# A gated feed-forward layer on one core: silu kept in PSUM, and split weights stored once and loaded for the second pair of batches

## The chip, the cores and the metric

The kernel runs on one core of a Trainium2 chip. The metric is the device time of one execution in microseconds. Three runs of the kernel before took 1659.5, 1660.83 and 1667.77 us; the median is 1660.83 us. TensorE multiplies matrices into PSUM; VectorE, ScalarE and GpSimd work on tiles (GpSimd on SBUF alone here); SyncE issues most DMAs.

## The reference

Four layers over x [4, 512, 512] in fp32. Each mixes x with a bidirectional decaying sum over time (WKV) and adds a feed-forward part: two with quantised weights, one mixture of experts, and at last a gated one. The change touches only that last one:

```python
x = fwht(x * SU_ug) / SCALE
x_up = x @ W_up.T * (Wscale_ug[:INTER] * SCALE)        # 512 -> 2048
x_gate = x @ W_gate.T * (Wscale_ug[INTER:] * SCALE)
x = jax.nn.silu(x_gate) * x_up
x = fwht(x * SU_dp) / SCALE
x = x @ W_down.T * (Wscale_dp * SCALE)                 # 2048 -> 512
```

## The kernel before

Layers 0 to 2 take the first 1078 us or so and are the same in both kernels. The function `gated_ffn` is layer 3. The batches are worked in two pairs: (0, 1), then (2, 3). For each pair the 2048 hidden channels go by in eight chunks of 256, so there are N = 16 chunks, n = 0 to 15, and chunk n and chunk n + 8 use the same weights. A chunk has two tiles of 128 channels, t = 0 and 1.

To keep the precision of fp32, each operand is split into a high part (a copy to fp32r) and a low part (the difference), and a product is three matmuls: high x high, high x low, low x high. On top of that chunks 1 to 15 use Winograd's form of a 2x2 block product: seven products (`p6`, `p1`, `p5`, `p7`, `p3`, `p2`, `p4`) in place of eight give gate and up for both batches of the pair. It needs sums of weight blocks (`mix`, on GpSimd, into the raw weights) and of inputs (`sum_of`: T1 to T4). `group(n, t)` issues the seven products of a tile, 42 matmuls; `down(n, b, o)` is the second projection for batch b and output tile o, six matmuls, so 48 per chunk.

Per tile and chunk:

- SyncE: `load_gate_up(n, t)` loads the raw weights, two DMAs of 256 KB (L1557), when the low part of the chunk before is made; `load_down(n)`.
- GpSimd: `mix(n, t)`, four operations (L2718 to L2723); `low(n, t)`, four (L2712, L2713); `low_h`, the low part of the hidden tile (L2733); `low_down` (L2728).
- ScalarE: `high(n, t)`, the high parts of the weights (L2569); `silu` (L2593); `seed`, a copy of p6 (L2600); `high_h` (L2606); `high_down` (L2577).
- VectorE: the sums `second_sum`, `fourth_sum`, `later_up` (L2991), `later_gate`, `sooner_up`; `hidden(n, b, t)` = gate x up (L2958); `add`, which scales the result of `down` and adds it to x (L2966).

For batch 1 of a pair (b = 1) `later_gate` writes the gate to SBUF (`u4`) and silu works there; for b = 0 silu reads PSUM bank 1 and writes an SBUF tile. `hidden` then multiplies two SBUF tiles. `h0` and `h1` are its events.

The order on each engine is written out by hand; every engine takes its queue in order. Chunks 7 and 15 are "swapped": both groups of the chunk come first, then the `down` of the chunk before. So at the change of pairs TensorE runs group(7,0), group(7,1), down(6), group(8,0), down(7), group(8,1), group(9,0), down(8) and so on. There the inputs of the second pair replace those of the first: ScalarE makes their high parts as each product of group(7,1) frees them (`high_of_last`), the low parts are made on VectorE (`low_of`: T2, B11, T1, T3) and on GpSimd (`low_of_on_pool`: B22, B21, T4). During chunks 2 to 7 the inputs of the second pair are prepared in between: gathers (GpSimd), `weigh_second`, `residual`, `z` (which needs a ratio, 1 MB, loaded by SyncE at L1616), `inner`, `outer` (VectorE). wh and wl, the high and low weights, have one buffer for each t.

## Time and profile before

| | us |
|---|---|
| median of three runs | 1660.83 |
| profiled execution | 1657.86 |
| its span | 1656.1 |
| TensorE busy | 1426.2 |
| VectorE busy | 1294.1 |
| ScalarE busy | 1046.7 |
| GpSimd busy | 728.4 |

The profile is of one execution. Times are from the start of its span. A row of the timeline has the start, the duration, the engine with its line and operation, what it writes and reads, how many instructions, and in brackets how long the engine stood idle before and what it waited for. Matmuls overlap in their records (about 0.39 us each, issued every 0.23 us), so counts over a stretch say more than busy time. The chain of waits goes back from the last instruction to whatever released each step.

### The profile page before, as it was taken

To read this page: it belongs to the slowest core of one execution; us is meant where nothing else is said; L and a number is where in the kernel's file an instruction comes from. 1 tells how busy PE (TensorE), PEld (TensorE's weight loads), DVE (VectorE), ACT (ScalarE), POOL (GpSimd) and SP (SyncE) were. 2 spreads that over 40 slices of the span, in tenths; PEclk is the share of its full clock that TensorE was granted. 3 is DMA by queue.
4 is the path that set the end of the run, shared out by engine and by line. 5 is a ranking of instruction groups with operands and counts; after the bars stand their busy time and mean duration, and the time that the engine had idled before them with its cause. 6 is when DMAs were issued, how large, how long until landed. Compare 5 with 4: busy or idle time off the path is not lost.

```text
span 1656.1 us, 19349 instructions
## 1 busy us (share of the span) xinstructions
PE 1426.2 (86%) x5976; PEld 890.1 (54%) x5976; DVE 1294.1 (78%) x1868; ACT 1046.7 (63%) x1390; POOL 728.4 (44%) x711
## 2 busy tenths in 40 slices
PE   5666579999886799997779999869899997999999
PEld 2222234444442456664644444446677765888887
DVE  7899679999997899995777787977668765555555
ACT  5766499999995789996338787844344533233231
POOL 0000133554431222220035454455988789777763
PEclk9999799999997899999779999979999999999999
DMA  7866641211204998884935445450232110311111
GB/s 287 280 204 209 241 159 64 77 64 65 75 21 129 256 234 208 210 191 119 347 115 187 153 161 165 165 191 31 97 102 77 65 45 24 123 48 55 52 38 51
DMA packets 115736, 222.93 MB, mean 135 GB/s; under 512 B 12532, under 2 KB 29428, under 8 KB 112948
## 3 DMA queue, kind: packets, MB, share of 16 engines
q1 hardware_dynamic: 100740, 186.31, 32.7%
q0 software_dynamic: 14896, 35.40, 9.8%
q8 instruction: 50, 0.82, 0.2%
q14 instruction: 50, 0.41, 0.1%
HBM read 152.71 MB, written 52.17 MB: 124 GB/s over the span
## 4 chain that ended last, share of the span: by engine, by line
PE 40%; POOL 4%; DVE 4%; issue 2%; DMA 1%; ACT 1%; DVEq 0%; ACTq 0%; POOLq 0%
PE ffn_psum L2817 15%; PE ffn_psum L2894 9%; PE moe_psum L2033 8%; PE moe_psum L2054 4%; PE moe_psum L2021 1%; PE ffn_psum L1733 1%; DMA rows_of_z<-moe_zrow 1%; POOL ffn_wl L2712 1%; PE ffn_psum L2836 1%; PE moe_psum L2044 0%; POOL ffn_wl L2713 0%; PE moe_psum L1972 0%; POOL ffn_hl L2733 0%; POOL zlo L1790 0%; DVE ffn_h L2958 0%
## 5 line engine op out<-in xcount | busy, mean ns | idle before, releaser
L2817 PE MATMUL ffn_psum<-zhi,ffn_wh 128*128 128x512 f32 x420 | 167.4, 399 | 7.8 <-DVE ffn_h L2991 6.2
L2817 PE MATMUL ffn_psum<-zhi,ffn_wl 128*128 128x512 f32 x420 | 166.2, 396 | 0.0
L2817 PE MATMUL ffn_psum<-zlo,ffn_wh 128*128 128x512 f32 x420 | 166.2, 396 | 0.0
L2966 DVE SCALAR_TENSOR_TENSOR x<-ffn_psum,ffn_out_scale,x 128x512 f32<-128x512 f32 x128 | 94.9, 748 | 58.9 <-PE ffn_psum L2894 58.6
L973 POOL TENSOR_SCALAR l_rr<-l_ss 128x1 f32<-128x1 f32 x32 | 16.8, 526 | 265.5 <-ACT l_junk L885 201.2
L2894 PE MATMUL ffn_psum<-ffn_hh,ffn_down_h 128*128 128x512 f32 x240 | 100.1, 417 | 16.2 <-DVE x L2966 12.1
L2894 PE MATMUL ffn_psum<-ffn_hl,ffn_down_h 128*128 128x512 f32 x240 | 95.3, 397 | 0.0
L2894 PE MATMUL ffn_psum<-ffn_hh,ffn_down_l 128*128 128x512 f32 x240 | 95.3, 397 | 0.0
L2817 PEld LDWEIGHTS ffn_psum<-zhi,ffn_wh 128*128 128x128 f32 x420 | 79.3, 189 | 28.8 <-DVE ffn_h L2991 7.1
L2733 POOL TENSOR_TENSOR ffn_hl<-ffn_h,ffn_hh 128x512 fp32r<-128x512 f32 x48 | 67.6, 1415 | 58.6 <-ACT ffn_hh L2606 57.4
L2712 POOL TENSOR_TENSOR ffn_wl<-up_front,ffn_wh 128x512 fp32r<-128x512 f32 x60 | 85.0, 1417 | 18.7 <-ACT ffn_wh L2569 18.7
L2817 PEld LDWEIGHTS ffn_psum<-zhi,ffn_wl 128*128 128x128 f32 x420 | 79.4, 189 | 18.7
L2817 PEld LDWEIGHTS ffn_psum<-zlo,ffn_wh 128*128 128x128 f32 x420 | 79.4, 189 | 18.3 <-issue 0.2
L2593 ACT ACTIVATE up_front<-up_front,ffn_gate_scale 128x512 f32<-128x512 f32 x30 | 21.8, 726 | 105.0 <-DVE up_front L2984 105.0
L333 POOL TENSOR_TENSOR wkv_k<-wkv_eu,wkv_k 128x512 f32<-128x512 f32 x32 | 51.9, 1622 | 76.3 <-ACT wkv_eu L323 76.3
L2248 POOL DMA_INDIRECT moe_zt<-rows_of_z,rt_token_list x39 | 39.9, 1023 | 102.4 <-DVE rt_token_list L2357 80.9
L2600 ACT ACTIVATE up_front<-ffn_psum 128x512 f32<-128x512 f32 x30 | 17.9, 598 | 94.6 <-PE ffn_psum L2817 81.7
L2033 PE MATMUL moe_psum<-up_front,moe_zc 128*128 x156 | 74.8, 603 | 0.0
L2054 PE MATMUL moe_psum<-moe_down,moe_hc 128*128 x156 | 72.2, 593 | 1.9 <-ACT moe_hc L2163 1.9
L2033 PE MATMUL moe_psum<-moe_up_back,moe_zc 128*128 x156 | 73.3, 592 | 0.0
L2569 ACT ACTIVATE ffn_wh<-up_front 128x1024 fp32r<-128x1024 f32 (+1 forms) x64 | 55.8, 923 | 24.4 <-POOL up_front L2723 16.8
L2713 POOL TENSOR_TENSOR ffn_wl<-up_front,ffn_wh 128x512 fp32r<-128x512 f32 (+1 forms) x60 | 68.4, 1139 | 0.0
(416 smaller groups left out, 4277.7 us busy)
## 6 DMA issues: line engine op xcount, KB each, us to landing
wkv_k<-in_fside SPq DMA_DIRECT2D x64, 256.0 KB, 4.8
ratio<-wkv_fn SPq DMA_DIRECT2D x64, 256.0 KB, 3.2
up_front<-in_gated SPq DMA_DIRECT2D x64, 256.0 KB, 2.8
wkv_ek<-exp_k SPq DMA_DIRECT2D x48, 256.0 KB, 3.0
wkv_ekv<-exp_k_times_v SPq DMA_DIRECT2D x48, 256.0 KB, 3.8
expert_out<-moe_eo SPq DMA_DIRECT2D x39, 256.0 KB, 2.2
up_front<-down_full SPq DMA_DIRECT2D x16, 512.0 KB, 3.7
x<-in_x SPq DMA_DIRECT2D x4, 1024.0 KB, 7.0
```

Source lines behind the costliest of these rows:

```text
L333: eng.tensor_tensor(self.k[p][:, :], self.eu[p][:, :], self.k[p][:, :], ALU.mult).then_inc(*self.E("euv").inc)
L2033: last = eng.matmul(p_gu[j % 2][:, :], zc[j % ZCS][:, k * P:(k + 1) * P], up[k][:, ds(columns[j], WCOL)], start=k == 0, stop=k == CT - 1)
L2054: last = eng.matmul(p_eo[j % 2][:, :], hc[j % 2][:, k * P:(k + 1) * P], down_w[:, ds(columns[j] + k * EXPERTS * CH, CH)], start=k == 0, st ...
L2248: eng.indirect_dma_start(zt[j % ZTS][:, :], None, d["z_rows"], at).then_inc(*block_in[j % ZTS].inc)
L2569: eng.activation(wh[t][:, at], start.raw[t][:, at], ACT.Copy).then_inc(*w_hi[t].inc)
L2593: eng.activation(into, src, ACT.Silu, scale=gate_s[:, n % NCHUNK, t:t + 1]).then_inc(*E("silu").inc)
L2712: eng.tensor_tensor(wl[t][:, sooner], start.raw[t][:, sooner], wh[t][:, sooner].bitcast(F32), ALU.subtract)
L2713: eng.tensor_tensor(wl[t][:, rest], start.raw[t][:, rest], wh[t][:, rest].bitcast(F32), ALU.subtract).then_inc(*w_lo[t].inc)
L2733: eng.tensor_tensor(hl[b][t], hf[b][t], hh[b][t].bitcast(F32), ALU.subtract).then_inc(*E(f"hl{b}").inc)
L2817: done = eng.matmul(bank, part[t][:, rows], of_z[:, z, cols], start=first and n == 0, stop=n == 5, skip_group_check=not first)
L2894: last = eng.matmul(banks[4 + j % DOWN_BANKS], w[:, rows], h[b][t], start=k == 0, stop=k == 3 * HT - 1)
L2966: eng.scalar_tensor_tensor(x, banks[4 + j % DOWN_BANKS], out_s[:, o:o + 1], x, ALU.mult, ALU.add).then_inc(*E("x").inc)
```

## The change

- `silu` works in place in PSUM: for b = 1 `later_gate` leaves its sum in the group's first bank and silu overwrites it there; for b = 0 it overwrites bank 1. `hidden` reads the gate from that bank and the other factor from SBUF.
- `group` takes the products in the order p6, p5, p1, and waits for `h1` before p5 and `h0` before p1, where it had waited for the silu and the sum.
- `keep(n, t)`: after the raw weights of the next chunk are asked for, SyncE stores wh and wl of chunks 1 to 7 to a DRAM tensor, 2 x 896 KB per tile. `high(n, t)` waits for the store of the chunk before. In chunks 9 to 15 `load_gate_up` waits for p4 of the tile one chunk earlier and loads both back; `high`, `low` and `mix` of these chunks are gone.
- At the change of pairs: ScalarE takes T1 before B11, makes `high_h(7, 1, *)` in chunk 7 and `high(8, 1)` after the seed of chunk 8. GpSimd makes `mix(8, 1)` before the low parts of the inputs and `low(8, 1)` after `low_h(7, 1, *)`. VectorE makes its four low parts in halves, T2 after `hidden`, the others behind the first six adds.
- The ratio's four events become two.

```diff
+def low_half(self, eng, kind, half):
+    at = slice(half * TIME, (half + 1) * TIME)
...
+    done = eng.tensor_tensor(self.zl[:, kind, at], self.whole[kind][:, at], self.zh[:, kind, at].bitcast(F32), ALU.subtract)
...
 def load_gate_up(n, t):
+    if n > NCHUNK:
+        eng.wait_ge(*part_done("p4", of(n - 1, t)))
+        for half, w in enumerate((wh, wl)):
+            eng.dma_start(w[t].bitcast(F32), rows_kept(n, t)[:, half * RAW:(half + 1) * RAW]).then_inc(*start.raw_in[t].inc)
+        return
     eng.wait_ge(*w_lo[t].at(2 * n - 1))
     start.load_gate_up(eng, n, t)
+    if n >= 2:
+        keep(n - 1, t)
+
+def keep(n, t):
+    for half, w in enumerate((wh, wl)):
+        eng.dma_start(rows_kept(n, t)[:, half * RAW:(half + 1) * RAW], w[t].bitcast(F32)).then_inc(*kept[t].inc)
...
 def high(n, t):
+    if n > NCHUNK:
+        return
+    if n >= 2:
+        eng.wait_ge(*kept[t].at(2 * (n - 1) - 1))
...
 def silu(n, b, t):
     if b:
         eng.wait_ge(*sum_done("c12", of(n, t)))
-        into, src = u4, u4
+        bank = banks[first_bank(of(n, t))]
     else:
         eng.wait_ge(*part_done("p2", of(n, t)))
-        eng.wait_ge(*E(f"hl{b}").at(2 * (n - 1) + t))
-        into, src = hf[b][t], banks[1]
-    eng.activation(into, src, ACT.Silu, scale=gate_s[:, n % NCHUNK, t:t + 1]).then_inc(*E("silu").inc)
+        bank = banks[1]
+    eng.activation(bank, bank, ACT.Silu, scale=gate_s[:, n % NCHUNK, t:t + 1]).then_inc(*E("silu").inc)
...
                 if n == NCHUNK:
-                    high_h(n - 1, 1, 0)
                     seed(n, 0)
-                    high_h(n - 1, 1, 1)
+                    high(n, 1)
                     high_down(n - 1)
...
                     high_of_last(T2, "p6")
+                    high_of_last(T1, "p5")
+                    high_of_last(B11, "p1")
                     silu(n, 1, 1)
-                    high_of_last(B11, "p1")
-                    high_of_last(T1, "p5")
...
-                    high(n + 1, 1)
                     high_h(n, 0, 0)
                     high_h(n, 0, 1)
+                    high_h(n, 1, 0)
+                    high_h(n, 1, 1)
...
                     low_h(n - 1, 1, 0)
                     low_h(n - 1, 1, 1)
+                    low(n, 1)
+                    mix(n + 1, 0)
                     low_down(n - 1)
...
                     low(n + 1, 0)
+                    mix(n + 1, 1)
                     for kind in ON_POOL:
                         inp.low_of_on_pool(eng, kind)
-                    mix(n + 1, 1)
-                    low(n + 1, 1)
                     low_h(n, 0, 0)
                     low_h(n, 0, 1)
-                    mix(n + 2, 0)
...
                 product(near, t, S2, T2).then_inc(*E("part").inc)
                 if g:
-                    eng.wait_ge(*silu_done((g - 1) // 2 + 1, 0, (g - 1) % 2))
+                    eng.wait_ge(*E("h1").at(2 * ((g - 1) // 2 + 1) + (g - 1) % 2))
+                renewed(T1)
+                product(far, t, S1, T1).then_inc(*E("part").inc)
+                if g:
+                    eng.wait_ge(*E("h0").at(2 * ((g - 1) // 2 + 1) + (g - 1) % 2))
                 renewed(B11)
                 product(banks[1], t, A11, B11).then_inc(*E("part").inc)
-                if g:
-                    eng.wait_ge(*sum_done("c12", g - 1))
-                renewed(T1)
-                product(far, t, S1, T1).then_inc(*E("part").inc)
...
-                up, gate = (hf[1][t], u4) if b else (u2, hf[0][t])
-                eng.scalar_tensor_tensor(hf[b][t], up, up_s[:, n % NCHUNK, t:t + 1], gate, ALU.mult, ALU.mult).then_inc(*E(f"h{b}").inc)
+                if b:
+                    up, gate = hf[1][t], banks[first_bank(of(n, t))]
+                else:
+                    up, gate = u2, banks[1]
+                    eng.wait_ge(*E("hl0").at(2 * (n - 1) + t))
+                eng.scalar_tensor_tensor(hf[b][t], gate, up_s[:, n % NCHUNK, t:t + 1], up, ALU.mult, ALU.mult).then_inc(*E(f"h{b}").inc)
...
-                eng.tensor_tensor(u4, banks[first_bank(g)], u4, ALU.add).then_inc(*E("sum").inc)
+                eng.tensor_tensor(banks[first_bank(g)], banks[first_bank(g)], u4, ALU.add).then_inc(*E("sum").inc)
...
-                        inp.low_of(eng, 1, T2)
-                        inp.low_of(eng, 1, B11)
                     hidden(n, 1, t)
                     sooner_up(n, t)
                     hidden(n, 0, t)
+                    if n == SWAPPED[0] and t == 1:
+                        inp.low_half(eng, T2, 0)
+                        inp.low_half(eng, T2, 1)
...
-                                if n == SWAPPED[0] and b == 0 and o in (0, 2):
-                                    inp.low_of(eng, 1, T1 if o == 0 else T3)
+                                if n == SWAPPED[0] and CT * b + o < 6:
+                                    inp.low_half(eng, (T1, B11, T3)[(CT * b + o) // 2], o % 2)
```

## Rows read from the trace of the kernel before

**Rows 1.** The page, part 1: busy time and share of the span.

```profile
PE 1426.2 (86%) x5976; PEld 890.1 (54%) x5976; DVE 1294.1 (78%) x1868; ACT 1046.7 (63%) x1390; POOL 728.4 (44%) x711
```

**Rows 2.** Busy time by stretches: stretch, length, engines, granted clock, DMA share, GB/s.

```profile
1180.00:1235.00 55.00, 47.97 (x204) 37.56 (x203) 39.60 (x41) 16.71 (x24) 48.61 (x45) 0.94 0.32 102
1235.00:1268.00 33.00, 31.49 (x136) 24.78 (x135) 27.61 (x31) 15.19 (x21) 31.38 (x29) 1.00 0.36 118
...
1340.00:1405.00 65.00, 53.59 (x219) 41.08 (x217) 35.82 (x39) 26.05 (x36) 60.87 (x50) 0.95 0.07 25
...
1448.00:1478.00 30.00, 30.00 (x131) 24.32 (x130) 16.32 (x22) 10.54 (x15) 23.02 (x22) 1.00 0.15 53
```

**Rows 3.** The chain of waits in the second pair: start, us, what.

```profile
1417.23 19.52 PE ffn_psum L2817 x84
1436.75 11.16 PE ffn_psum L2894 x48
```

**Rows 4.** Timelines, 1180 to 1202, then one stretch, then the chain.

```profile
1180.97 6.86 DVE L2958 SCALAR_TENSOR_TENSOR ffn_h<-ffn_h,ffn_up_scale,up_front 128x512 f32<-128x512 f32 x1 [0.86 <-ACT up_front L2593]
1188.47 4.16 DVE L2958 SCALAR_TENSOR_TENSOR up_front<-up_front,ffn_up_scale 128x512 f32<-128x512 f32 x1
...
1185.92 1.28 POOL L2712 TENSOR_TENSOR ffn_wl<-up_front,ffn_wh 128x512 fp32r<-128x512 f32 x1
...
1193.34 0.79 PE L2894 MATMUL ffn_psum<-ffn_hh,ffn_down_h 128*128 128x512 f32 x1 [5.36 <-DVE x L2966]
...
1193.30:1197.00 3.70, 3.66 (x9) 2.88 (x10) 2.00 (x3) 0.63 (x1) 2.87 (x3) 0.50 0.73 240
...
1202.28 16.74 PE ffn_psum L2817 x72
```

**Rows 5.** Two lines of VectorE: count, ns min/median/max, first and last start.

```profile
L2958 DVE SCALAR_TENSOR_TENSOR ffn_h<-ffn_h,ffn_up_scale,up_front x30: 737/980/6860, 1155.9 to 1629.4; 128x512 f32<-128x512 f32 x30
...
L2966 DVE SCALAR_TENSOR_TENSOR x<-ffn_psum,ffn_out_scale,x x128: 733/751/753, 1144.7 to 1652.9; 128x512 f32<-128x512 f32 x128
```

**Rows 6.** Timelines of VectorE and TensorE in chunk 4.

```profile
1256.81 1.78 DVE L2958 SCALAR_TENSOR_TENSOR ffn_h<-ffn_h,ffn_up_scale,up_front 128x512 f32<-128x512 f32 x1
...
1259.22 1.06 DVE L2958 SCALAR_TENSOR_TENSOR up_front<-up_front,ffn_up_scale 128x512 f32<-128x512 f32 x1
...
1261.00 0.50 PE L2894 MATMUL ffn_psum<-ffn_hh,ffn_down_h 128*128 128x512 f32 x1 [1.51 <-DVE x L2966]
```

**Rows 7.** Timelines of GpSimd and TensorE at the change of pairs.

```profile
1352.05 1.74 POOL L1767 TENSOR_TENSOR up_front<-in_g 128x512 f32<-128x512 f32 x1
...
1390.41 1.30 POOL L2712 TENSOR_TENSOR ffn_wl<-up_front,ffn_wh 128x512 fp32r<-128x512 f32 x1 [1.25 <-ACT ffn_wh L2569]
...
1397.34 0.73 POOL L2718 TENSOR_TENSOR up_front<-up_front 128x256 f32<-128x256 f32 x1
...
1403.99 1.75 POOL L2729 TENSOR_TENSOR ffn_down_l<-up_front,ffn_down_h 128x512 fp32r<-128x512 f32 x1
...
1378.77 0.50 PE L2894 MATMUL ffn_psum<-ffn_hh,ffn_down_h 128*128 128x512 f32 x1 [2.65 <-DVE x L2966]
...
1402.45 0.79 PE L2817 MATMUL ffn_psum<-zhi,ffn_wh 128*128 128x512 f32 x1 [6.21 <-DVE ffn_h L2991]
```

**Rows 8.** VectorE between two adjacent groups; the silu's row on the page.

```profile
1425.86 1.39 DVE L2958 SCALAR_TENSOR_TENSOR ffn_h<-ffn_h,ffn_up_scale,up_front 128x512 f32<-128x512 f32 x1 [0.86 <-ACT up_front L2593]
...
1427.89 0.75 DVE L2958 SCALAR_TENSOR_TENSOR ffn_h<-up_front,ffn_up_scale,ffn_h 128x512 f32<-128x512 f32 x1
...
L2593 ACT ACTIVATE up_front<-up_front,ffn_gate_scale 128x512 f32<-128x512 f32 x30 | 21.8, 726 | 105.0 <-DVE up_front L2984 105.0
```

**Rows 9.** Ratio issue and first use; DMA GB/s in 40 slices of 1404:1424.

```profile
1235.43 0.38 SPq L1616 DMA_DIRECT2D up_front<-ratio  x1
...
1243.10 2.75 DVE L1698 SCALAR_TENSOR_TENSOR in_g<-in_g,in_su,up_front 128x512 f32<-128x512 f32 x2
...
GB/s 0 0 0 0 0 66 246 336 279 373 291 377 111 53 0 0 98 279 307 328 385 397 406 393 414 402 402 402 381 209 406 37 16 0 0 0 0 0 0 0
```

More of the change, by code:

```diff
@@ L37 @@
 SUMS_AS_MADE = (T1, T2, T3, T4)
-FIRST_RENEWED, RENEWED, ON_POOL = (T2, T1, T4, T3), (T2, B11, T1, T3, B22, B21, T4), (B22, B21, T4)
+FIRST_RENEWED, RENEWED, ON_POOL = (T2, T1, T4, T3), (T2, T1, B11, T3, B22, B21, T4), (B22, B21, T4)
 RAW = 7 * BLOCK
@@ L1577, in __init__ @@
         self.y, self.g = [start.y, y1], [g0, g1]
-        self.ratio_in = [core.event(f"in3_ratio{b}", 16) for b in range(BATCH)]
+        self.ratio_in = [core.event(f"in3_ratio{b}", 16) for b in range(2)]
         self.e = {}
@@ L1615, in load_ratio @@
             eng.wait_ge(*self.E("cols_of_y").at(CT * i + CT - 1))
-        eng.dma_start(self.ratio_of(i).rearrange("p (k t) -> p k t", k=CT), ratio[:, :, i * TIME:(i + 1) * TIME]).then_inc(*self.ratio_in[i].inc)
+        eng.dma_start(self.ratio_of(i).rearrange("p (k t) -> p k t", k=CT), ratio[:, :, i * TIME:(i + 1) * TIME]).then_inc(*self.ratio_in[i % 2].inc)
     def gather(self, eng, i, tiles=range(TPB)):
@@ L1695, in z @@
         if k == 0:
-            eng.wait_ge(*self.ratio_in[i].at(0))
+            eng.wait_ge(*self.ratio_in[i % 2].at(i // 2))
         eng.wait_ge(*self.E("gate").at(n))
@@ L1786, in low_of @@
         eng.tensor_tensor(self.zl[:, kind, :], self.whole[kind], self.zh[:, kind, :].bitcast(F32), ALU.subtract).then_inc(*self.E("low").inc)
+    def low_half(self, eng, kind, half):
+        at = slice(half * TIME, (half + 1) * TIME)
+        if half == 0:
+            eng.wait_ge(*self.E("high").at(self.nth(1, kind)))
+        done = eng.tensor_tensor(self.zl[:, kind, at], self.whole[kind][:, at], self.zh[:, kind, at].bitcast(F32), ALU.subtract)
+        if half:
+            done.then_inc(*self.E("low").inc)
     def low_of_on_pool(self, eng, kind):
@@ L2481, in gated_ffn @@
     DOWN_BANKS = 3
-    PARTS, SUMS = ("p6", "p1", "p5", "p7", "p3", "p2", "p4"), ("u2", "u4", "c22", "c12", "c21")
+    PARTS, SUMS = ("p6", "p5", "p1", "p7", "p3", "p2", "p4"), ("u2", "u4", "c22", "c12", "c21")
     of = lambda n, t: 2 * (n - 1) + t
@@ L2490, in gated_ffn @@
     down_hi, down_lo = E("down_hi"), E("down_lo")
+    kept = [core.event(f"ffn3_kept{t}", 16) for t in range(HT)]
     with ExitStack() as s:
@@ L2521, in _, with rows_kept @@
         def _(eng):
+            def rows_kept(n, t):
+                return d["kept_weights"][ds(((n % NCHUNK - 1) * HT + t) * P, P), :]
             def load_gate_up(n, t):
+                if n > NCHUNK:
[3 more added lines that the diff above has]
+                    return
                 eng.wait_ge(*w_lo[t].at(2 * n - 1))
                 start.load_gate_up(eng, n, t)
+                if n >= 2:
[3 more added lines that the diff above has]
+                    eng.dma_start(rows_kept(n, t)[:, half * RAW:(half + 1) * RAW], w[t].bitcast(F32)).then_inc(*kept[t].inc)
             def load_down(n):
@@ L2707, in low @@
             def low(n, t):
+                if n > NCHUNK:
+                    return
                 for piece, at in enumerate(pieces(n)):
@@ L2715, in mix @@
             def mix(n, t):
+                if n > NCHUNK:
+                    return
                 slot = lambda k: start.raw[t][:, k * BLOCK:(k + 1) * BLOCK]
@@ L2846, in renewed @@
                         eng.wait_ge(*inp.low_done(n // NCHUNK, kind))
-                eng.wait_ge(*w_lo[t].at(2 * n))
+                eng.wait_ge(*(w_lo[t].at(2 * n) if n <= NCHUNK else start.raw_in[t].at(2 * n + 1)))
                 if g == 0:
@@ L3056, in _ @@
                         inp.outer(eng, 2, (2, 3))
-                    if n == SWAPPED[0] and t == 1:
-                        inp.low_of(eng, 1, T2)
-                        inp.low_of(eng, 1, B11)
                     hidden(n, 1, t)
@@ L3097, in build @@
         down_mid, down_full = (nc.dram_tensor(n, [FF3, CH], F32).ap() for n in ("down3_mid", "down3_full"))
+        kept_weights = nc.dram_tensor("kept_weights", [(NCHUNK - 1) * HT * P, 2 * RAW], F32).ap()
         z_rows = nc.dram_tensor("rows_of_z", [TOK, CH], F32).ap()
@@ L3100, in build @@
         ek, ekv = (nc.dram_tensor(n, [P, CT * TOK], F32).ap() for n in ("exp_k", "exp_k_times_v"))
-        d = dict(d, down3=down_full, out=out, ek=ek, ekv=ekv, z_rows=z_rows, expert_out=expert_out)
+        d = dict(d, down3=down_full, out=out, ek=ek, ekv=ekv, z_rows=z_rows, expert_out=expert_out, kept_weights=kept_weights)
         sb = lambda n, shape, dt=F32: core.sb(ctx, n, shape, dt)
```

3 lines of the change are left out of this document (2 added, 1 removed).

## Prediction

> **What bounds the kernel now.** I read the page's busy shares first [rows 1]: TensorE is busy 86% of the span, so any gain is time in which TensorE stands still. The table by stretches [rows 2] says where that is. In layer 3 a 128x512 matmul is issued every 0.2325 us: a group of 42 and a `down` of 48 follow each other in 9.76 and 11.16 us in the chain [rows 3]. Dividing the counts in [rows 2] by that: in 1448 to 1478, 131 matmuls need 30.5 us of 30, so TensorE never stops. In 1180 to 1235, 204 need 47.4 of 55 us (7.6 lost), in 1235 to 1268 1.4, in 1340 to 1405, 219 need 50.9 of 65 (14.1 lost). The second pair of batches (chunks 8 to 15, after about 1406) is thus at TensorE's own rate and can't be gained on. What the change can win lies before it, in some 27 us lost between 1180 and 1406.
>
> Two mechanisms make these losses. **First, VectorE's `hidden`.** At 1180.97 it took 6.86 us and at 1188.47 4.16 us, while GpSimd's subtractions ran at their usual 1.28 us [rows 4]; `down` then waited 5.36 us for VectorE's `add`, and after that idle stretch the granted clock was 0.50, the 1.2 GHz level, for nine matmuls in 3.7 us [rows 4], 0.41 us each. `hidden` has both tensors in SBUF and ranges from 737 to 6860 ns (30 in the row shown). `add`, the same operation with one of them in PSUM, lies between 733 and 753 ns in all 128 cases [rows 5], many of them beside GpSimd's work. **Second, GpSimd's queue at the change of pairs**: from 1342 to 1405.7 the chain is nearly all GpSimd, and TensorE waits 2.65 and 6.21 us in it [rows 7].
>
> **The change part by part.**
>
> (1) *Silu stays in its PSUM bank.* Each `hidden` then has one SBUF input, the form of `add`, so I price it at 0.75 us. Between 1180 and 1200 that removes the 6.86 and the 4.16. `down(1)` could run from 1183.52 for 48 x 0.2325 = 11.16 us to 1194.7; it ended at 1202.28 in the chain [rows 4]: **7.6 us**. The GpSimd results it needs next are there (`low(2,1)` had ended at 1188.4). At 1256.81 `hidden` took 1.78 and its partner 1.06 us, before a TensorE wait of 1.51 us [rows 6]: 1.03 + 0.31 = 1.3 us; the pattern stands twice (again in chunk 6, before a wait as long): **2.6 us**. ScalarE's silu now writes PSUM instead of SBUF. No row has that; the silu from SBUF to SBUF takes 0.726 us [rows 8], and I bound the new one by half of that less and half more (0.36 us each way). It ends 1.1 us before anything waits (next part), so I take 0.
>
> The Trainium skill, "SBUF — State Buffer", section "Who interferes with whom", says that a VectorE instruction with two SBUF inputs contends with a GpSimd instruction that reads SBUF, that one with a single SBUF input does not, and that the loser is blocked for one whole instruction. On the first two points the rows agree. By the third, `hidden` at 1180.97 could have lost no more than the 1.3 us of one GpSimd instruction, and the first term would be about 2 x 1.3 = 2.6 us instead of 7.6. The row shows 6.86 us over five GpSimd instructions, so the measurement decides and the term stays.
>
> (2) *New order in `group`: T2, T1, B11.* The bank of the gate sum is now free only at `h1`, and bank 1 only at `h0`, where before the sum and the silu were enough. Queued behind these waits is all of TensorE. Between two adjacent groups in the second pair the old `hidden` for b = 1 ended at 1427.25 and that for b = 0 at 1428.64 [rows 8]; the earlier group ended at 1426.99 (1417.23 + 9.76), so p5 is wanted at 1428.38 and p1 at 1429.78: covers of 1.1 and 1.1 us, and (1) adds 0.6 more. Cost 0. `second_sum` moves 1.4 us later and `fourth_sum` to about 1432.6, before p7's sum at 1432.66 needs it. If the cover goes, each microsecond is paid at each pair of adjacent groups.
>
> (3) *Stores of 14 x 1.835 MB* (2 x 128 x 1792 x 4 bytes each) in the first pair. The nearest stores are the eight `out` sends, which with the loads around them moved 0.38 to 0.41 MB per us at their densest [rows 9]; one pair of stores is then 4.6 us of the queues (7.3 us at the 0.25 of their emptier slices). They wait on nothing that an engine needs, and `high(n,t)`, which now waits for them, comes 11 us or more after `low`. What they can delay is what lies behind them on SP's queue: the raw weights (wanted 8 us or more later), and the ratio of batch 2, issued at 1235.43 and used by VectorE at 1243.10 [rows 9]. GpSimd gets ahead by less than TensorE (its queue is 88% busy there [rows 2]), so two stores of 1.8 MB, 1 MB of loads and 1 MB of gathers stand some 6 us closer to it: 6.7 MB at 0.4 is 16.8 us from about 1220, landing near 1237 where `z` would ask at about 1234.5. `z` holds back `hidden`, and that TensorE by (2). Bounds 0 and 5 us; I take **2 us lost**, the difference of those times less the little cover.
>
> (4) *The change of pairs.* GpSimd loses `mix(9,0)`, four operations from 1397.34 to 1400.3 [rows 7]: 3.0 us. `high(8,1)` now follows the seed instead of holding it up and GpSimd no longer waits 1.25 us for it [rows 7]. Four operations before 1364 took 1.72 to 1.76 us instead of 1.30 beside a two-SBUF `hidden`, with two more pairs after it: about 1.8 + 1.4 = 3.2 us. Sum 7.4, so `low_down(7)`, which ended at 1405.74, ends near 1398.3. VectorE's low parts are cut into halves between the adds; so `down(6)` is held up less than the 2.65 us, and group(8,0) starts near 1383 instead of 1387.3 and ends near 1393 (its last product waits for `low_h(7,1,0)`, now ahead of `low(8,1)`, near 1391). The next to be late is then `low_down(7)` itself: `down(7)` starts at 1398.3 instead of 1405.83, 7.5 us. TensorE will have stood about 5 us, and by the nine slow matmuls of [rows 4] that costs 9 x 0.18 = 1.6 us in `down(7)`, which the old run paid ahead of it, in p4; I subtract 1.5: **6.0 us** (3.5 to 8).
>
> (5) *Second pair.* Weights come ready: no `high`, `low`, `mix`. These 4.5 + 3 us of GpSimd per tile are hidden now, so their removal gives 0. The loads may start only when p4 of the same tile one chunk earlier is done, and must be there 11.16 + 9.76 = 20.9 us later. At 0.4 MB per us 1.835 MB takes 4.6 us, at 0.25 7.3 us: hidden by a whole `down` and a group. The exception is load(15,1), since groups 15,0 and 15,1 are adjacent: 9.76 us. Landing at 7 to 9 us, cost 0, up to 4. load_down(9) stands behind eight output sends: 4.4 MB, about 14 us; ScalarE's silu behind it is wanted at 19. Cost 0.
>
> Sum: 7.6 + 2.6 - 2 + 6.0 = 14.2 us. The profiled execution took 1657.86 us (span 1656.1 and 1.8 around it), so 1643.7; the median of the runs shown is 3 us above it at 1660.83, which gives 1646.6. I take the middle of the two, **1645**.
>
> **The rivals.** *A, the blocking moves.* VectorE keeps operations with two SBUF inputs (`weigh_second`, `z`, `inner`, the low halves); with all of it shifted by 8 us, one of them may fall where GpSimd runs eight subtractions in a row, as `hidden` did. The price is that row's: 6 us, so 1651. For it: these took up to 1.8 us each beside GpSimd; against: none of them came near 6.86. The Trainium skill, "SBUF — State Buffer", same section, says that issue order decides who is blocked, which is this rival. *B, the stores crowd SP's queue* more than (3) says, at both ratios and for the raw weights: the 5 us bound instead of 2, and as much again at n = 5: 1653. For it: no spare at 1235; against: 9 us between load and ratio at n = 6. *C, slower: the loads bind the second pair.* It decides at 1.835 MB in 20.9 us, 88 GB/s. Were they to run at 75 GB/s, each of 14 would be 3.6 us late: 50 us, so 1695. Against it: 0.38 MB per us and more in [rows 9]. *D, the second SBUF input is not what held `hidden` for 6.86 us*, as no GpSimd instruction is that long. If only the long hold has another cause and stays, some 5 us of (1) are gone, 1650; if every `hidden` stays as it is, only (4)'s queue order remains, 4 us, with (3) against it: 1659. Against it: `add`'s 128 cases [rows 5]. By the one-instruction rule quoted under (1) it is the first of these two.
>
> **How the numbers follow.** Forecast 0.62, A 0.16, B 0.12, C 0.04, D 0.06. From terms (1), (3) and (4) at their better ends the time is 1637; A and B reach 1653, and together 1657. Range 1636 to 1657. The bound of 0.5% (8.3 us, about what a measurement of this kernel can tell from no change) lies at 1652.5. Faster: forecast, most of A, a little of B, 0.78. Same: the rest of A and B, and D, 0.17. Slower: C and the worst of B, 0.05.
>
> **What would show it.** All `hidden` at 0.75 us; no TensorE wait above 2 us between 1180 and 1340; `z` of batch 2 waiting for its ratio or not; `down(7)` starting some 15 us earlier than 1405.83 (8.2 from before 1340 and 7.5 in the change of pairs), with `low_down` as what it waited for; from there 30.7 us per chunk. A group in the second pair that waits for a load, or a `down` that waits for VectorE, makes the forecast wrong.

## The result, and the profile after

The changed kernel takes 1656.84 us (median of 9 executions) against 1665.7 us for the kernel before (median of 9 beside it). The ratio is 0.9941, 95% interval 0.9919 to 0.9963: **9.8 us faster**, 6.2 to 13.5. One of the nine executions, 1753.02 us at a granted clock of 0.82, ran in a slower state and is left out of the ratio. The forecast was 15.8 us; the sign was right and the size was not. 1660.83 x 0.9941 = 1651 is what rival A gave.

The layers before layer 3 are the same in all kernels here, yet group(1,0) starts anywhere between 1146.8 and 1157.1 us in the 14 profiles. So I measure layer 3 by itself: from the first matmul of group(1,0) to the end of the span, 509.05 us before and 501.15 after, 7.9 us less. Where profiles share their code, their instants counted from there agree within some 0.1 to 0.3 us (after and only_silu differ by 0.1 at most up to down(5)); one difference of rate is named below. A layer 3 figure is of one execution, and all are held against the one of before, so they carry less than the ratios. In every run that has both, the ratio gives the larger gain, by 0.3 us (both) to 4.5 us (before_gaps). The profiled execution of before took 1657.86 us, less than any of its other executions here (1657.96 to 1672.78), so its layer 3 may be a shorter one than most; which of the two measures is nearer is open.

First the busy time by stretches of the kernel after, moved by 8.5 us against [rows 2] for the later start (columns as there).

```profile
1188.50:1243.50 55.00, 48.51 (x209) 39.04 (x208) 36.80 (x42) 16.46 (x24) 47.39 (x47) 0.94 0.63 234
1243.50:1276.50 33.00, 32.78 (x140) 25.65 (x139) 27.65 (x32) 15.62 (x22) 29.25 (x26) 1.00 0.53 183
1348.50:1413.50 65.00, 58.87 (x243) 46.15 (x242) 36.40 (x49) 25.23 (x35) 56.11 (x47) 0.95 0.22 81
1456.50:1486.50 30.00, 30.00 (x130) 24.16 (x129) 15.73 (x22) 6.16 (x11) 7.70 (x6) 1.00 0.38 140
```

The third stretch now holds 243 matmuls instead of 219: the change of pairs gave what was hoped. The first holds 209 instead of 204 and its granted clock is still 0.94: there TensorE still stands. The two lines of VectorE that answer to [rows 5], `hidden` first (columns as there):

```profile
L2993 DVE SCALAR_TENSOR_TENSOR ffn_h<-ffn_psum,ffn_up_scale,ffn_h x30: 737/751/752, 1164.3 to 1630.0; 128x512 f32<-128x512 f32 x30
L2993 DVE SCALAR_TENSOR_TENSOR up_front<-ffn_psum,ffn_up_scale,up_front x15: 750/751/751, 1166.3 to 1622.1; 128x512 f32<-128x512 f32 x15
L2993 DVE SCALAR_TENSOR_TENSOR ffn_h<-ffn_psum,ffn_up_scale,up_front x15: 750/751/753, 1181.6 to 1631.9; 128x512 f32<-128x512 f32 x15
...
L3001 DVE SCALAR_TENSOR_TENSOR x<-ffn_psum,ffn_out_scale,x x128: 735/750/753, 1153.3 to 1653.6; 128x512 f32<-128x512 f32 x128
```

All 60 `hidden` take 0.75 us; none is held any more. But the time appears again 32 us later, in `down(2)`. The timeline of the kernel after (start, us, engine, line, what; in brackets the idle time before it and what ended it):

```profile
1217.46 2.54 POOL L2763 TENSOR_TENSOR ffn_hl<-ffn_h,ffn_hh 128x512 fp32r<-128x512 f32 x2
1219.21 9.99 DVE L1635 SCALAR_TENSOR_TENSOR up_front<-in_g,moe_weight,up_front 128x512 f32<-128x512 f32 x2
1219.97 1.28 POOL L2740 TENSOR_TENSOR ffn_wl<-up_front,ffn_wh 128x512 fp32r<-128x512 f32 x1
...
1223.72 1.25 POOL L2741 TENSOR_TENSOR ffn_wl<-up_front,ffn_wh 128x256 fp32r<-128x256 f32 x1
...
1228.61 1.17 POOL L2741 TENSOR_TENSOR ffn_wl<-up_front,ffn_wh 128x256 fp32r<-128x256 f32 x1
...
1231.96 0.79 PE L2925 MATMUL ffn_psum<-ffn_hh,ffn_down_h 128*128 128x512 f32 x1 [6.49 <-DVE x L3001]
1232.55 0.63 PE L2925 MATMUL ffn_psum<-ffn_hl,ffn_down_h 128*128 128x512 f32 x1
...
1403.98 0.76 PE L2925 MATMUL ffn_psum<-ffn_hh,ffn_down_h 128*128 128x512 f32 x1 [5.58 <-issue]
```

`weigh_second` (L1635) of batch 2, which has both tensors in SBUF, needs 9.99 us for two instructions while GpSimd runs `low(3,1)` and `low(4,0)` without an interval. The `add`s behind it come late, TensorE waits 6.49 us, and its next matmuls follow each other every 0.43 us instead of 0.2325 (granted clock 0.50 from 1231.90 to 1236.00, the 1.2 GHz level). It is the picture of [rows 4] with another victim. The last row is `down(7)`: it waited 5.58 us for `low_down(7)`, which ended at 1403.89 behind `low(8,1)`.

Start times in us from the first matmul of group(1,0), read from the timelines of TensorE:

| | before | after | difference |
|---|---|---|---|
| group(2,1) = end of down(1) | 55.06 | 46.04 | -9.0 |
| group(3,1) = end of down(2) | 88.10 | 87.29 | -0.8 |
| group(4,1) | 121.03 | 118.91 | -2.1 |
| group(6,1) | 193.30 | 190.59 | -2.7 |
| down(7) | 258.78 | 248.43 | -10.4 |
| group(8,1) | 270.02 | 261.25 | -8.8 |
| end of the span | 509.05 | 501.15 | -7.9 |

So 9.0 us were won in `down(1)` and 8.2 of them lost in `down(2)`; the change of pairs gave 6.1. The theory to test: **a VectorE instruction with two SBUF inputs is held as long as GpSimd's subtractions follow each other without a pause; the change took one instruction out of the way, and the next of that kind stood in the next run.** The rivals: the hold has to do with the gathers or the place and not with the operands; or the silu did nothing and all of the gain is from the change of pairs.

### The profile page after: what moved, and what is told of

Same layout as the page of the kernel before. It is cut to its first block, busy times and chain, and to the rows that moved or that the text cites. A ratio compares the mean times of both kernels' runs of the same rounds, so it can differ in the third digit from the quotient of the medians.

```text
span 1656.7 us, 19197 instructions
## 1 busy us (share of the span) xinstructions
PE 1432.3 (86%) x5976; PEld 894.0 (54%) x5976; DVE 1277.4 (77%) x1872; ACT 1021.1 (62%) x1362; POOL 608.8 (37%) x599
## 4 chain that ended last, share of the span: by engine, by line
PE 38%; POOL 6%; DVE 4%; issue 2%; ACT 1%; DMA 1%; DVEq 0%; POOLq 0%; ACTq 0%
PE ffn_psum L2847 13%; PE ffn_psum L2925 9%; PE moe_psum L2041 8%; PE moe_psum L2062 4%; POOL ffn_hl L2763 1%; PE moe_psum L2029 1%; POOL ffn_wl L2740 1%; PE ffn_psum L1733 1%; POOL ffn_wl L2741 1%; PE ffn_psum L2866 1%; POOL up_front L1623 0%; PE moe_psum L2052 0%; PE moe_psum L1980 0%; DMA in_g<-expert_out,moe_source 0%; POOL up_front L2751 0%
## 5 line engine op out<-in xcount | busy, mean ns | idle before, releaser
L2619 ACT ACTIVATE ffn_psum<-ffn_psum,ffn_gate_scale 128x512 f32<-128x512 f32 x60 | 37.6, 661 | 111.0 <-DVE ffn_psum L3019 110.9
L2763 POOL TENSOR_TENSOR ffn_hl<-ffn_h,ffn_hh 128x512 fp32r<-128x512 f32 x48 | 64.1, 1343 | 99.5 <-ACT ffn_hh L2632 99.4
L3007 DVE TENSOR_TENSOR up_front<-ffn_psum,up_front 128x512 f32<-128x512 f32 x30 | 20.7, 691 | 81.8 <-PE ffn_psum L2847 81.8
L2763 POOL TENSOR_TENSOR ffn_hl<-up_front,ffn_hh 128x512 fp32r<-128x512 f32 x16 | 21.5, 1342 | 126.3 <-ACT ffn_hh L2632 126.3
L519 DVE SCALAR_TENSOR_TENSOR wkv_fd<-wkv_fd,wkv_eu 128x512 f32<-128x512 f32 x64 | 43.5, 679 | 31.5 <-ACT wkv_eu L510 31.5
```

Of the source, the lines that this page charges most:

```text
L519: eng.scalar_tensor_tensor(fd, fd, 1e-8, r0, ALU.add, ALU.mult).then_inc(*self.E("residual").inc)
L2619: eng.activation(bank, bank, ACT.Silu, scale=gate_s[:, n % NCHUNK, t:t + 1]).then_inc(*E("silu").inc)
L2763: eng.tensor_tensor(hl[b][t], hf[b][t], hh[b][t].bitcast(F32), ALU.subtract).then_inc(*E(f"hl{b}").inc)
L3007: eng.tensor_tensor(u2, banks[1], u2, ALU.add).then_inc(*E("sum").inc)
```

## The experiments

**Silu alone.** The kernel before with the two parts that belong together (at the change of pairs ScalarE and VectorE take T1 ahead of B11 to fit):

```
-                into, src = u4, u4
+                bank = banks[first_bank(of(n, t))]
...
-PARTS = ("p6", "p1", "p5", ...)
+PARTS = ("p6", "p5", "p1", ...)
```

> The kernel before with the silu in its PSUM bank and the new order T2, T1, B11 in group, and nothing else of the change: the weights are split again in the second pair and the order at the change of pairs is the old one. Layer 3, from the first matmul of group(1,0) to the end of the span, is 509.05 us in the profile of before and 501.15 in that of after. Theory (the blocking moves): down(1) loses its 7.6 us stall, and as much comes back in down(2), where weigh_second meets eight GpSimd subtractions in a row; about 1.6 us stay there and 1 at chunks 4 and 6: layer 3 shorter by 2 to 4 us, near 506, and a ratio of 0.998. The prediction's term (1) as it stood: shorter by 10.2 us, ratio 0.994. Rival (silu in PSUM is worth nothing, all of the gain is the change of pairs): shorter by 0 to 1 us.

Measured: layer 3 504.26 us, 4.8 less; ratio 0.9951 (0.9931 to 0.9970). `down(1)` ends at 46.02, `weigh_second` takes 9.94 us for two, group(3,1) starts at 87.39: the move of the hold is as in the kernel after. The size expected was too small: besides 2.8 us up to group(6,1), it also gives 1.95 us between group(6,1) and group(8,1) (74.77 instead of 76.72), as VectorE no longer stretches GpSimd's instructions there (four that took 1.72 to 1.76 us take 1.30).

**Change of pairs alone.** The kernel before with the new orders there on ScalarE, GpSimd and VectorE (part of the edit):

```
-                    high_h(n - 1, 1, 0)
                     seed(n, 0)
-                    high_h(n - 1, 1, 1)
+                    high(n, 1)
                     high_down(n - 1)
...
                     low_h(n - 1, 1, 1)
+                    low(n, 1)
+                    mix(n + 1, 0)
                     low_down(n - 1)
```

> The kernel before with only the new orders of ScalarE, GpSimd and VectorE at the change of pairs (high(8,1) behind the seed, low(8,1) and mix(9,0) moved ahead of low_down(7), low parts in halves between the adds); silu and group order are the old ones, the weights are split again in the second pair. Theory: from the start of group(6,1) to the start of group(8,1) was 76.7 us before and 70.7 after; this part alone gives most of that, 4 to 6 us, since mix(9,0) still stands ahead of low_down(7) here (3 us that only the stored weights take away) and the two-SBUF hidden still stretches GpSimd's subtractions: layer 3 near 505, ratio 0.997. Rival (the gain there comes from what left GpSimd's queue, not from the order): 0 to 1 us.

Measured: layer 3 510.92 us, ratio 0.9997 (0.9976 to 1.0018): the rival is right, the order by itself is worth nothing (77.55 us from group(6,1) to group(8,1), 0.8 more than before). It needs what the other parts take away.

**Without the stored weights.** The kernel after, split again in the second pair:

```
-                if n >= 2:
-                    keep(n - 1, t)
...
-                if n > NCHUNK:
-                    return
```

> The kernel after without the stored weights: they are loaded raw, split and summed again in the second pair, and nothing is stored. If the stores and loads cost what the two profiles suggest (0 in the first pair, 0.9 us in the second, where the traffic makes a matmul of the chain 0.4% longer), and mix(9,0) back ahead of low_down(7) costs 3 us: layer 3 near 503, 1 to 3 us longer than after. If the stores hold up what lies behind them on the queue by 2 us, as the prediction had it: 500 to 502, no longer than after. If the stored weights are what gave all of the gain at the change of pairs: near 507.

Measured: layer 3 503.92 us, ratio 0.9951 (0.9933 to 0.9969). From group(6,1) to group(8,1) it takes 73.76 us against 70.66: 3.1 us, the four operations of `mix(9,0)`. In `down(2)` the first `weigh_second` alone took 9.94 us here. With only_silu this splits the 6.1 us: 1.95 from `hidden`, 1.0 from the order, 3.1 from `mix(9,0)`. The 0.9 us that after loses in the second pair against before isn't the traffic: gather_early, with the same loads, has the old 19.52 and 11.16 us per group pair and `down`, where the one execution of after has 19.60 and 11.20 everywhere.

**The gather ahead of the subtractions.**

```
+                    if n == 3:
+                        gather(3, (0, 1))
                     low(n, 1)
```

> The kernel after with gather(3,(0,1)) moved ahead of low(3,1) on GpSimd. GpSimd then issues four indirect DMAs (5 us without an SBUF operand) where weigh_second of tiles 0 and 1 runs, and the eight subtractions come after. Theory (a VectorE operation with two SBUF inputs is held as long as GpSimd's 128x512 subtractions follow each other without a gap): the two weigh_second take 1.5 us instead of 9.99; the subtractions then meet the weigh_second of tiles 2 and 3 between the adds of down(2), each held up to 5 us, but TensorE has three banks of cover there, so I expect a wait of 2 to 3 us instead of 6.5 and layer 3 at 497 to 499. Rival (the place in the kernel makes the hold, not GpSimd's work: the gathered rows, the DMA): 9.99 us stays and layer 3 is 501.

Measured: layer 3 501.66 us, ratio 0.9945 (0.9924 to 0.9966), no gain; the timeline of VectorE shows why.

```profile
1216.20 1.91 DVE L1635 SCALAR_TENSOR_TENSOR up_front<-in_g,moe_weight,up_front 128x512 f32<-128x512 f32 x2
...
1221.24 0.74 DVE L1635 SCALAR_TENSOR_TENSOR up_front<-in_g,moe_weight,up_front 128x512 f32<-128x512 f32 x1
1221.90 1.41 DVE L3001 SCALAR_TENSOR_TENSOR x<-ffn_psum,ffn_out_scale,x 128x512 f32<-128x512 f32 x2
1223.22 9.52 DVE L1635 SCALAR_TENSOR_TENSOR up_front<-in_g,moe_weight,up_front 128x512 f32<-128x512 f32 x1
```

The same two instructions take 1.91 us at the same place in VectorE's queue: what GpSimd does beside them sets their time, not the place. But the run of eight subtractions then meets tile 3, a **single** instruction that takes 9.52 us, over seven of the eight and two sums of `mix`, until GpSimd waits for its own result. I had not expected it to last through; TensorE waited 7.6 us for it instead of 2 to 3.

**One operand from a bank.** For batch 2 the first operand is an idle PSUM bank and no longer the gathered row: the kernel leaves out the second expert's row of that batch.

```
-            eng.scalar_tensor_tensor(self.row(i, t), self.tile(i, t), ...
+            eng.scalar_tensor_tensor(self.row(i, t), self.banks[7] if i == 2 else self.tile(i, t), ...
```

> The kernel after, where weigh_second of batch 2 reads a PSUM bank (bank 7, idle there) in place of the gathered row as its first operand: a part of the computation is changed (the second expert's row of batch 2 is left out), the place of each instruction, its waits and GpSimd's work stay. Theory (two SBUF inputs of VectorE against GpSimd's unbroken subtractions): the two instructions take 1.5 us together instead of 9.99, TensorE does not wait in down(2), and layer 3 is 8 us shorter than after's 501.15, near 493. Rival (the second SBUF input is not what holds it; the place or the gather DMA is): 10 us stay, layer 3 501.

Measured, in one execution: 1.40 us for the two, layer 3 494.89 us, 6.3 less. This settles that the operand is a cause: with order, waits and GpSimd's work unchanged, the second SBUF input alone makes the difference between 9.99 and 1.40. `down(2)` gained 8.9 us. What is missing is a new wait, in the waits of VectorE (1225 to 1262) and of TensorE (1205 to 1262), as us in total, times, longest:

```profile
DVE in_g L1698 <- DMA up_front<-ratio: 3.9, 1, 3.9
...
PE ffn_psum L2847 <- DVE ffn_h L2993: 2.7, 1, 2.7
```

`z` (L1698) waits for the ratio of batch 2, and through it `hidden` and TensorE: step (3) of the prediction, which the hold had covered.

**Narrow subtractions.**

```
+                    for k in range(at.start, at.stop, BLOCK):
+                        one = slice(k, k + BLOCK)
+                        done = eng.tensor_tensor(wl[t][:, one], ...
```

> The kernel after with every low made of 128x256 subtractions only, seven of them instead of three 128x512 and one 128x256. In the profile of after weigh_second got in at the 128x256 instructions; where the gather was moved up it did not, and stayed held for 9.52 us over eight subtractions and two sums, until GpSimd had waited for its own result. If a narrow instruction lets VectorE in: each weigh_second under 2 us, layer 3 near 494. If only an interval in which GpSimd reads nothing does: the two weigh_second take 10 us or, as the row of subtractions is 1.1 us longer, 11, and layer 3 is 502 to 503.

Measured, in one execution: the two `weigh_second` 3.37 us together, the others 1.30 each; `down(2)` gained 7.7 us. A 128x256 instruction does let VectorE in here, though in gather_early two of them did not. What makes the difference is open. Layer 3 is 499.24 us all the same: the ratio needed 13.2 us to land, `z` waited 5.5 us for it and TensorE 4.2 us for `hidden` behind `z`.

**Pauses.** The kernel after; `first` is the first of the two subtractions of a piece:

```
+                    first.then_inc(*E("scales").inc)
+                    eng.wait_ge(*E("scales").at(1 + gap_count[0]))
                     eng.tensor_tensor(wl[t][:, rest], ...).then_inc(*w_lo[t].inc)
+                    eng.wait_ge(*w_lo[t].at(2 * n + piece))
```

> The kernel after where GpSimd waits for its own last result after each subtraction of low(3,1) to low(7,0), so that no two of them follow without an interval; nothing is moved. Such a wait costs about 0.1 us, as between the sums of mix (four per tile and tile: 0.4 us on an engine that stands idle 6 us per chunk there). Theory (VectorE is held until GpSimd pauses): each weigh_second takes 1.3 us at most, the 6.5 us wait in down(2) goes, the z and inner operations of batches 2 and 3 too are held for one subtraction at most; layer 3 493 to 494 instead of 501, ratio to before 0.990. Rival (a pause that short lets nobody in, or the two take turns so that both are slower): layer 3 500 or more.

Measured: layer 3 494.04 us, ratio **0.9888** (0.9869 to 0.9906). The timeline of the next kernel, which has the same pauses, shows how they work (GpSimd, then VectorE):

```profile
1218.29 1.29 POOL L2742 TENSOR_TENSOR ffn_wl<-up_front,ffn_wh 128x512 fp32r<-128x512 f32 x1
1219.65 1.65 POOL L2748 TENSOR_TENSOR ffn_wl<-up_front,ffn_wh 128x512 fp32r<-128x512 f32 x1
1221.38 1.62 POOL L2742 TENSOR_TENSOR ffn_wl<-up_front,ffn_wh 128x512 fp32r<-128x512 f32 x1
1223.08 0.74 POOL L2748 TENSOR_TENSOR ffn_wl<-up_front,ffn_wh 128x256 fp32r<-128x256 f32 x1
...
1217.59 4.26 DVE L1635 SCALAR_TENSOR_TENSOR up_front<-in_g,moe_weight,up_front 128x512 f32<-128x512 f32 x2
```

1218.29 + 1.29 is 1219.58, and the next subtraction starts at 1219.65: VectorE goes in at a pause of 0.07 us, and the subtraction then takes 1.65 instead of 1.28 us. The 4.26 us are the two `low_h` and the first subtraction, which have no pause between them, and then one more.

**Pauses, and low_down(7) first.** ScalarE likewise makes `high_down(7)` ahead of `high(8,1)`.

```
+                    low_down(n - 1)
                     low(n, 1)
                     mix(n + 1, 0)
-                    low_down(n - 1)
```

> The kernel gaps with low_down(7) ahead of low(8,1) on GpSimd and high_down(7) ahead of high(8,1) on ScalarE. In the profile of after down(7) waited 5.6 us for low_down(7), which stood behind the 4.4 us of low(8,1); that tile is wanted only by group(8,1), a whole down later. Theory: down(7) starts 4.4 us earlier after group(8,0) than in gaps, and group(8,1) finds its weights: layer 3 near 489, ratio 0.987. Rival (low(8,1) then becomes what group(8,1) waits for, or the low parts of the hidden values are late next): 0 to 1 us, layer 3 493.

Measured: layer 3 487.90 us, ratio **0.9871** (0.9856 to 0.9887). `down(7)` starts 11.20 us after group(8,0) instead of 15.54 in gaps, 4.3 us earlier, and lasts 11.23 instead of 13.42 us. Both differences stand in the two traces; the two ratios differ by 2.8 us, and their intervals overlap. TensorE's row in the timeline, to be held against the 5.58 above; the granted clock was 1.00 after it (1391.50 to 1395.50):

```profile
1391.58 0.47 PE L2934 MATMUL ffn_psum<-ffn_hh,ffn_down_h 128*128 128x512 f32 x1 [1.27 <-issue]
1391.89 0.39 PE L2934 MATMUL ffn_psum<-ffn_hl,ffn_down_h 128*128 128x512 f32 x1
```

**A store behind the ratio.** `both`, with

```
                     inp.load_ratio(eng, 2)
+                    keep(4, 0)
```

> The kernel both (pauses between GpSimd's subtractions, low_down(7) first) where the store of the kept weights (4,0), 1.8 MB, is issued behind the ratio of batch 2 instead of ahead of it. In the profile of both the ratio was issued at 1235.10 and needed 10.4 us to land, z waited 2.69 us for it and TensorE 1.5 us for hidden behind z. Theory (term (3) of the prediction, hidden in after by the hold of weigh_second): at some 0.4 MB per us the ratio lands 4.5 us earlier, z waits for nothing, group(4,1) starts 1.3 to 1.5 us earlier: layer 3 486.4 instead of 487.9. Rival (the ratio's landing is set by its own megabyte, the gathers and the raw weights, not by the store): within 0.3 us of 487.9.

Measured: the ratio lands 8.8 us after its issue instead of 10.4, `z` waits 1.02 us, group(4,1) starts 0.45 us earlier, and layer 3 is 487.82: the rival's figure. Around the start of group(4,1) three two-input instructions of `inner` and `outer` (L1709, L1718, L1723) take 1.19, 1.05 and 1.19 us instead of 0.69, 0.68 and 0.84, so that the next `hidden` starts only 0.1 us earlier: the 0.45 is given back. Its ratio, 0.9856 (0.9830 to 0.9882), can't be told from that of both.

**Pauses in the kernel before.** The edit of gaps, from low(2,1) on, in the kernel before:

```
+                    apart = 2 <= n <= 7 and (n, t) not in ((2, 0), (7, 1))
```

> The kernel before with only the pauses: from low(2,1) to low(7,0) GpSimd waits for its own last result after each subtraction. Silu, group order, change of pairs and weights are those of before. Theory (what held hidden for 6.86 us in down(1) was GpSimd's unbroken run): hidden at that place is held over the two low_h and the first subtraction, some 4.5 us, its partner for 1.3; down(1) no longer waits 5.36 us and layer 3 is 6 to 9 us shorter than 509.05, near 501, with no operand moved to PSUM; ratio 0.993. Rival (only the operand in PSUM helps; pauses make the hold shorter, but GpSimd, the chain's engine up to that point, falls behind by 0.4 us per tile and gives it back): 507 to 510.

Measured: `hidden` 4.28 us instead of 6.86, its partner 1.06 instead of 4.16, and `down(1)` ends at 47.71, 7.35 us earlier, as expected. But the ratio is 0.9978 (0.9963 to 0.9993) and layer 3 509.83 us, 0.9 of it the slower rate in the second pair that the execution of after has too: the rival's range. Group(4,1) starts only 0.7 us earlier than before: in chunk 4 VectorE's timeline has five two-input instructions among the subtractions. The first took 3.15 us over the two `low_h`, which have no pause, the others 1.8 each, 10.3 us together; in the kernel before, without any pause, the same five took 1.64, 1.23, 1.78, 1.06 and 1.13, 6.8 us together. The 3.5 us between them are what the stretch from `down(3)` to group(4,1) got longer, 16.49 instead of 12.95.

```profile
1258.30 3.15 DVE L1707 TENSOR_TENSOR in_spare<-in_g 128x512 f32<-128x512 f32 x1
1261.37 1.78 DVE L1709 TENSOR_TENSOR in_g<-in_g 128x512 f32<-128x512 f32 x1
1263.07 1.79 DVE L2967 SCALAR_TENSOR_TENSOR ffn_h<-ffn_h,ffn_up_scale,up_front 128x512 f32<-128x512 f32 x1
...
1265.49 1.83 DVE L2967 SCALAR_TENSOR_TENSOR up_front<-up_front,ffn_up_scale 128x512 f32<-128x512 f32 x1
...
1268.57 1.79 DVE L1707 TENSOR_TENSOR in_g<-in_g 128x512 f32<-128x512 f32 x1
```

So pauses cap a long hold but do not shorten short ones, and the silu in PSUM makes fewer instructions that can be held. The pauses gave 7.1 us on top of it (gaps against after) and nothing in layer 3 without it (the ratio leaves 1.2 to 6.2 us).

**The gather between the two tiles.**

```
                     low(n, 1)
+                        gather(3, (0, 1))
                     low(n + 1, 0)
```

> The kernel after with gather(3,(0,1)) between low(3,1) and low(4,0) on GpSimd: the run of eight subtractions is cut into two of four by 5 us without an SBUF operand; no pause, nothing else. Theory (the hold is as long as the run): the first weigh_second is held to the end of low(3,1), 5 us, the second takes 0.75, those of tiles 2 and 3 fall into the gathers or are held by low(4,0) up to 4.4 us; TensorE's wait in down(2) is 2 to 4 us instead of 6.5 and layer 3 497 to 499. Rival (each two-input instruction loses a fixed number of GpSimd's instructions wherever these stand): 501.

Measured, in one execution: layer 3 500.44 us. The two `weigh_second` took 6.23 us and tile 3 again 4.36, the whole of `low(4,0)`. Each hold ended in the 128x256 subtraction that closes its run of four, as the theory has it, but two short holds (waits of 2.7 and 3.3 us on TensorE) cost as much as a long one: both fall where the banks of `down(2)` leave TensorE no cover.

**Both, without the stored weights.** The edit of no_keep in both:

> The kernel both without the stored weights (raw weights loaded, split and summed again in the second pair, nothing stored). It prices term (3), which after hid behind the hold of weigh_second, and what the stored weights are worth where nothing else covers them. In both, z of batch 2 waited 2.69 us for its ratio, and the interval from the start of group(3,1) to that of down(3) was 21.38 us, 1.86 more than the 19.52 of two groups without a wait. Theory (3.6 MB of stores ahead of the ratio): without them the ratio lands some 5 us or more after its issue instead of 10.4, z waits for nothing and that interval is 19.6 to 20.4. At the change of pairs the pauses don't reach, and low_down(7) stands first: mix(9,0) behind it now delays only what comes after, so I expect 0 to 1 us there. Layer 3 486.5 to 488: no longer than both, so the stored weights would be worth nothing. Rival (the stored weights are worth their 3 us of GpSimd time at the change of pairs here too): 490 to 491.

Measured: layer 3 **486.11** us, ratio **0.9842** (0.9824 to 0.9859), median 1637.39 us: the shortest layer 3 of all, 22.9 us less than before (the interval overlaps that of both). The ratio's row among the DMA issues of `both`, from 1226 to 1262 (KB, us from issue to landing):

```profile
up_front<-ratio SPq DMA_DIRECT2D x1, 1024.0 KB, 10.4
```

And that of this kernel:

```profile
up_front<-ratio SPq DMA_DIRECT2D x1, 1024.0 KB, 5.7
```

Without the stores it needs 5.7 us, `z` doesn't wait, and group(3,1) to `down(3)` takes 19.65 instead of 21.38 us: the stores cost 1.7 us. From group(6,1) to group(8,1) the two kernels differ by 0.04 us: with `low_down(7)` first, `mix(9,0)` delays nothing. So the stored weights bring nothing once the queue is in order; in the kernel after their 3.1 us was the price of a queue order.

## Why the prediction was right or wrong

- **(1) Silu in its bank: the step that failed is its first term.** "Down(1) could run from 1183.52 ... 7.6 us" was true at its place (9.0 us measured at group(2,1), 7.4 within `down(1)` and 1.6 because it started earlier), and `hidden` fell to 0.75 us in all 60 cases. But it was carried to the end of the span, and 8.2 us of it came back in `down(2)`. That was rival A, at 0.16; only_silu and bank_operand show it, and the net of both stretches was 0.8 us. The argument against it, that none of the other two-input instructions "came near 6.86", read their mildness as a property of theirs. It was a matter of when they came. Before, the first two `weigh_second` began beside the third subtraction of `low(3,1)`, the first of them went in at the 128x256 one that follows, and then GpSimd paused for 0.96 us (GpSimd, then VectorE, kernel before):

```profile
1219.54 1.29 POOL L2712 TENSOR_TENSOR ffn_wl<-up_front,ffn_wh 128x512 fp32r<-128x512 f32 x1
1220.80 1.26 POOL L2713 TENSOR_TENSOR ffn_wl<-up_front,ffn_wh 128x256 fp32r<-128x256 f32 x1
1223.02 1.42 POOL L2712 TENSOR_TENSOR ffn_wl<-up_front,ffn_wh 128x512 fp32r<-128x512 f32 x1 [0.96 <-ACT ffn_wh L2569]
...
1219.72 2.90 DVE L1635 SCALAR_TENSOR_TENSOR up_front<-in_g,moe_weight,up_front 128x512 f32<-128x512 f32 x2
```

After, they began ahead of all eight subtractions, and GpSimd did not pause between the two tiles. I had the price of a hold from a row, but I didn't lay VectorE's two-input instructions, shifted by 8 us, beside GpSimd's runs.
- The second term of (1), 2.6 us for two patterns, was right: `down(3)` to group(4,1) shrank from 12.95 to 11.60 us and `down(5)` to group(6,1) from 16.73 to 15.48. Some 0.7 us of it went again in between, where the `inner` and `z` stood otherwise.
- **(2) The order T2, T1, B11 cost nothing**, as predicted: in the second pair 19.52 and 11.16 us stand as before wherever the execution ran at the old rate. ScalarE's silu from bank to bank takes 0.661 us on average, less than the 0.726 in [rows 8].
- **(3) Stores: 2 us predicted, nothing seen in after, 1.7 us measured.** The mechanism was right (the ratio of batch 2 late, `z` before `hidden`), but the 10 us that VectorE was held in `down(2)` covered it: the ratio was issued 11.2 us after the last store ahead of it and landed in 5.8 us, in both 3.9 us after it and in 10.4. bank_operand, narrow and gaps brought it up, both against both_no_keep prices it.
- **(4) The change of pairs: 6.0 us predicted, 6.06 measured**, and `low_down(7)` was what `down(7)` waited for: it started 7.6 us earlier than before by this step alone (7.5 predicted), after 5.58 us of standing (5 predicted). The parts: `mix(9,0)` 3.0 us predicted and 3.1 measured; `hidden` and the 1.25 us of waiting 4.4 less 1.5 for slow matmuls, 2.9 predicted, and 1.95 + 1.0 measured. The order alone gave nothing, which the sum hadn't told apart. Of the 15.7 us by which `down(7)` was to start earlier, 10.4 came; what is missing is what `down(2)` took back.
- **(5) The second pair: 0 predicted, 0 found.** No TensorE wait for a load.
- **Rival B**: the stores cost 1.7 us where nothing covers them, not its 5 us and more. **C** did not occur. **D** is excluded by bank_operand. As for the rule of the Trainium skill, "SBUF — State Buffer", section "Who interferes with whom": that an instruction with one SBUF input doesn't contend agrees with 60 `hidden` and bank_operand. That the one issued first has the ports and the other is blocked for one whole instruction agrees with the short holds (1.13 us in the rows below), not with the long ones: within the 9.52 us of gather_early nine GpSimd instructions ran that had all started after VectorE's, and the measurement decides.
- **What stays open is what makes a hold long.** The theory says too much if it takes any unbroken run: in the kernel after, at the change of pairs, four low halves of VectorE with two SBUF inputs stand in an unbroken run of 128x512 subtractions, and the two engines take turns (GpSimd, then VectorE):

```profile
1383.93 1.74 POOL L1799 TENSOR_TENSOR zlo<-in_g,zhi 128x512 fp32r<-128x512 f32 x1
1385.63 1.73 POOL L1798 TENSOR_TENSOR zlo<-in_g,zhi 128x512 fp32r<-128x512 f32 x1
1387.33 1.74 POOL L1799 TENSOR_TENSOR zlo<-in_g,zhi 128x512 fp32r<-128x512 f32 x1
...
1383.39 1.13 DVE L1792 TENSOR_TENSOR zlo<-in_g,zhi 128x512 fp32r<-128x512 f32 x1
1385.10 1.12 DVE L1792 TENSOR_TENSOR zlo<-in_g,zhi 128x512 fp32r<-128x512 f32 x1
1386.80 1.11 DVE L1792 TENSOR_TENSOR zlo<-in_y,zhi 128x512 fp32r<-128x512 f32 x1
```

Each long hold of layer 3 in these traces, over 2.5 us for one instruction, begins where GpSimd hasn't paused since its last gather. No run takes the gathers away there, so a part of theirs isn't excluded. It isn't enough either: right behind gathers, at 1255.53 in the kernel after, two `z` took 3.72 us together and went in at 128x512 instructions. Shown is that the second SBUF input is needed (bank_operand) and that a pause ends a hold (gaps, both).

The sum in layer 3 with what was measured: 14.2 forecast, +1.4 (down(1) gave 9.0 instead of 7.6), -8.2 (down(2)), +2.0 (stores covered), -0.7 (between), +0.1 (change of pairs), -0.9 (the rate of that one execution in the second pair) = 7.9 us.

## What to carry to other kernels

When a stall in a queue is taken away, everything behind it on that engine moves, and the moved instructions of the same kind must be laid beside the other engine's work again: a gain at one place counts only once the next such meeting has been looked at. Take it away on both sides: fewer VectorE instructions with two SBUF inputs, and no long run of GpSimd without a pause; moving a block of work about (the gathers) only chose another victim. And before buying queue time with memory traffic, as the stored weights did, try which instruction should stand first in the queue: here that gave 6.1 us of layer 3 for nothing, and made the traffic useless.
